# Attention exponentials of a two-layer graph network: one ScalarE operation, or eight with the row maximum as bias and the row sum accumulated

## The chip, the core and the metric

The kernel runs on one core of a Trainium2 chip. The metric is the device time of one execution in microseconds, the median of several runs.

## The reference, cut to what matters

There are 128 graphs of 64 nodes with 384 features and a random 0/1 adjacency matrix (one edge in sixteen). Two layers follow each other, each on a layer-normalised and clipped input and each with a residual. The first is attention; the change lies in it:

```python
q = x @ W1.T + b1
k = x @ W2.T + b2
att = jnp.einsum('bnd,bmd->bnm', q, k) / 28.0
dia_att = jax.nn.softmax(jnp.where(mask0, NEG, att), axis=2)
...
fusion_att = jax.nn.softmax(jnp.where(mask0, NEG, dia_att * prior_att), axis=2)
g_x1 = jnp.einsum('bnm,bmd->bnd', fusion_att, x) @ W3.T + b3
no_self_att = jax.nn.softmax(jnp.where(mask1, NEG, att), axis=2)
g_x2 = jnp.einsum('bnm,bmd->bnd', no_self_att, g_x1) @ W4.T + b4
return g_x1 + g_x2
```

So each score matrix is used in two softmaxes: `dia_att` over the edges (what is off them is masked) and `no_self_att` over the rest. Each needs a row maximum, an exponential and a row sum. A third exponential makes `fusion_att`. The second layer mixes neighbours' features in both directions of the edges, with its own weights.

## The kernel before

**Tiling.** Two graphs fill the 128 partitions, and four such pairs make one step: the kernel runs 16 steps, called turns, of eight graphs. A turn's scores are 128 rows by 4 pairs by 64 columns. Both softmaxes stand in one tile `a` of [128, 8, 64]: blocks 0 to 3 are the scores masked to the edges, blocks 4 to 7 those masked to the rest.

**Order.** There is no scheduler: each engine has a function `turn(t)` in which its order is written out by hand, and engines wait for each other by semaphores with counts. The steps are overlapped: within turn t the engines do the second half of step t, the attention of step t+1 (`n` in the code) and the normalisation of step t+2 (`m`). Turns 0 to 14 each hold the attention of the next step; step 0 has its attention in the preparation ahead of turn 0, beside the work on the weights. So what the change touches is run 16 times, 15 of them in turns. DMAs are issued by SyncE alone, ahead of use.

**The attention of a step, by engine and line.**
- TensorE makes the scores (`att_job`); ScalarE copies them to `sc` (`copy_scores`, L532).
- VectorE, `shift_scores`: multiply by the 0/1 mask (L737), add a large negative number where masked (L741), row maximum `amax` of eight blocks (L743), subtract it from `a` (L745).
- ScalarE, `exp_scores` (L538): one exponential over all 512 columns of `a`, with the scale `ATT_SCALE` as an immediate, into `e`. Ahead of it on ScalarE stand the four operations of `norm0` of step t+2 (L483), behind it `high_h(t+2, 0)` (L489), `exp_fusion` (L542), `high_h(t+2, 1)` and `copy_fT` (L546).
- VectorE meanwhile does `edge_rows` (L698), `mean_scales` (L704) and `result_self(t, 0)` (L798). Then `weights`: row sum `esum` (L751), its reciprocal `rsum` (L753), a product with the inverse degree (L755), and `z` (L757), the input of the third exponential. Then `result_adj(t, 0)` (L805), `off_edge_weights` into `An` (L764), `result_rev(t, 0)` (L812).
- VectorE, `fusion`: `zm` (L772), its sum, reciprocal and the weights `Fn` (L779). Then `result(t, 1)` and `result(t, 2)`, each of L798, L805 and L812.
- TensorE transposes `Fn` (L1077) and `An` (L1080) in `fT_job(n)`. Behind that it waits for `v_out` (L1200), a semaphore that `result_rev(t, 1)` raises as its second count in the turn, and goes on with `self_job(t, 3)`, whose first matmul is on `rank` and `drow`, `adj_job(3)`, `af_job(n)`, `hT_job(m)` and `rev_job(3)`; all accumulate in PSUM banks that VectorE empties in `result`. The next turn begins on TensorE with `yz_job`, on VectorE with `split_yz`.

VectorE's short steps of the attention count themselves on two semaphores: `v_a` (three a step) and `v_f` (eight a step), each waited for by the next step in line.

Of the kernel before, what the change touches and what calls it, by code (L numbers as in the profile page):

```python
# [34 lines left out]
ALU = mybir.AluOpType  # L35
ACT = mybir.ActivationFunctionType
AX = mybir.AxisListType

P = 128
GRAPHS, N, D = 128, 64, 384  # L40
TILES = 4
# [12 lines left out]
ATT_SCALE = 1.0 / (28.0 * H_SCALE * H_SCALE)  # L54
# [51 lines left out]
def build(nc, x, adj_lay, adj_nat, w12, w34, w1, cols, rows_in, wr, b3, b4, out):  # L106
# [4 lines left out]
    with ExitStack() as ctx:  # L111
        def sb(name, shape, dt=F32):
            return ctx.enter_context(nc.sbuf_tensor(name, shape, dt))

        def sem(name):
            return ctx.enter_context(nc.semaphore(name))
# [85 lines left out]
        a = sb("a", [P, 2 * TILES, N])  # L202
        e = sb("e", [P, 2 * TILES, N])
        amax = sb("amax", [P, 2 * TILES])
        esum = sb("esum", [P, 2 * TILES])
        rsum = sb("rsum", [P, 2 * TILES])
        rsd = sb("rsd", [P, TILES])
# [59 lines left out]
        s_exp = sem("s_exp")  # L267
# [21 lines left out]
        v_a = sem("v_a")  # L289
        v_f = sem("v_f")  # L290
# [182 lines left out]
        def _(act):  # L473
# [61 lines left out]

            def exp_scores(t):
                act.wait_ge(v_a, t.count(3, 3))
                nc.scalar.activation(e[:], a[:], ACT.Exp, scale=ATT_SCALE).then_inc(s_exp, 1)  # L538

            def exp_fusion(t):  # L540
                act.wait_ge(v_f, t.count(8, 5))
                nc.scalar.activation(zx[:], z[:], ACT.Exp).then_inc(s_zexp, 1)  # L542

            def copy_fT(t):
# [15 lines left out]
            def turn(t):  # L560
# [36 lines left out]
                if more:  # L597
                    exp_scores(n)
                if more2:
                    high_h(t.plus(2), 0)  # L600
                if more:
                    exp_fusion(n)
# [31 lines left out]
            act.wait_ge(v_scale[1], 6)  # L634
            high_weight("W3T", W3s, w34_in[2], 1, s_W3_hi)
            exp_scores(first)
            high_product("W34T", W34_bank, W34_full, 1, s_W34_hi, (0,))
            exp_fusion(first)
            high_product("W34T", W34_bank, W34_full, 1, s_W34_hi, (1, 2))
            norm0(Turn(0, 1))  # L640
# [12 lines left out]
        def _(dve):  # L653
# [80 lines left out]
            def shift_scores(t):  # L734

                dve.wait_ge(s_sc, t.count(1, 1))
                nc.vector.tensor_tensor(a[:].rearrange("p (m t) j -> p m t j", m=2),  # L737
                                        sc[:].unsqueeze(1).broadcast_to([P, 2, TILES, N]),
                                        mask[:].rearrange("p (m t) j -> p m t j", m=2), ALU.mult).then_inc(v_a, 1)
                dve.wait_ge(v_a, t.count(3, 1))  # L740
                nc.vector.tensor_tensor(a[:], a[:], neg[:], ALU.add).then_inc(v_a, 1)  # L741
                dve.wait_ge(v_a, t.count(3, 2))
                nc.vector.tensor_reduce(amax[:], a[:], AX.X, ALU.max).then_inc(v_f, 1)  # L743
                dve.wait_ge(v_f, t.count(8, 1))
                nc.vector.tensor_tensor(a[:], a[:], amax[:].unsqueeze(2).broadcast_to([P, 2 * TILES, N]),  # L745
                                        ALU.subtract).then_inc(v_a, 1)

            def weights(t):

                dve.wait_ge(s_exp, t.count(1, 1))  # L750
                nc.vector.tensor_reduce(esum[:], e[:], AX.X, ALU.add).then_inc(v_f, 1)  # L751
                dve.wait_ge(v_f, t.count(8, 2))
                nc.vector.reciprocal(rsum[:], esum[:]).then_inc(v_f, 1)  # L753
                dve.wait_ge(v_f, t.count(8, 3))
                nc.vector.tensor_tensor(rsd[:], rsum[:, 0:TILES], rdeg[:, 0], ALU.mult).then_inc(v_f, 1)  # L755
                dve.wait_ge(v_f, t.count(8, 4))
                nc.vector.tensor_tensor(z[:], e[:, 0:TILES], rsd[:].unsqueeze(2).broadcast_to([P, TILES, N]),  # L757
                                        ALU.mult).then_inc(v_f, 1)

# [9 lines left out]
            def fusion(t):  # L769

                dve.wait_ge(s_zexp, t.count(1, 1))
                nc.vector.tensor_tensor(zm[:], zx[:], edges[:], ALU.mult).then_inc(v_f, 1)  # L772
                dve.wait_ge(v_f, t.count(8, 6))
                nc.vector.tensor_reduce(fsum[:], zm[:], AX.X, ALU.add).then_inc(v_f, 1)
                dve.wait_ge(v_f, t.count(8, 7))
                nc.vector.reciprocal(frec[:], fsum[:]).then_inc(v_f, 1)
                dve.wait_ge(v_f, t.count(8, 8))
                for half in range(2):
                    last = nc.vector.tensor_tensor(Fn[:, :, half * N:(half + 1) * N], zm[:],  # L779
                                                   frec[:].unsqueeze(2).broadcast_to([P, TILES, N]), ALU.mult)  # L780
                last.then_inc(v_Fn, 1)
# [54 lines left out]
            def turn(t):  # L836
# [34 lines left out]
                if more:  # L871
                    shift_scores(n)
                    edge_rows(n)
                    mean_scales(n)
                result_self(t, 0)
                if more:
                    weights(n)
# [4 lines left out]
                if more:  # L882
                    fusion(n)
# [88 lines left out]
            for g in range(2):  # L972
                dve.wait_ge(s_h_hi, g + 1)
                nc.vector.tensor_tensor(h_parts[graph(1 - g), 0, :, g], h[graph(g)], h_parts[graph(g), 0, :, g],
                                        ALU.subtract).then_inc(h_lo_placed, 1)
                if g == 0:
                    largest(1)
                    shift_scores(first)
# [7 lines left out]
            edge_rows(first)  # L986
            norm0_stats(Turn(0, 1))
            weights(first)
            off_edge_weights(first)
            low_weight("W3T", W3s, 1, (s_W3_hi, 1), v_W3_lo)  # L990
            dve.wait_ge(bias_in, 32)
            nc.vector.tensor_tensor(bias0[:], bias0[:], b4bc[:], ALU.add).then_inc(v_bias, 1)
            fusion(first)
            dve.wait_ge(bias_full, 1)
            dve.wait_ge(v_bias, 1)
# [326 lines left out]
```

## Time and profile before

| what | value |
|---|---|
| median of 3 runs | 878.88 us |
| lowest and highest | 878.69 and 879.62 us |
| the profiled execution, its own time | 878.7 us |
| its span in the profile | 876.9 us |
| mean granted TensorE clock | 0.975 of full speed |

The profile is one execution. Times in it are microseconds from the start of the span; what lies outside the span is 1.8 us. PE is TensorE (its weight loads stand apart as PEld), DVE VectorE, ACT ScalarE, POOL GpSimd. A timeline line gives start, duration, engine, line of the kernel, operation, output and inputs with their shapes, and in brackets how long the engine had been idle before it and which operation ended that. An "x4" merges four operations that follow each other. TensorE's matmuls are pipelined and their ends are modelled, so their starts are what to read. A row that groups operations gives their busy time and the mean of one.

### The profile page before, as it was taken

How to read it: one execution, taken by the hardware profiler on the slowest of the kernel's cores; microseconds unless marked ns; L12 is line 12 of the kernel's file. 1: busy time of each engine (PE TensorE's matmuls, PEld its weight loads, DVE VectorE, ACT ScalarE, POOL GpSimd, SP SyncE). 2: the span in 40 equal slices, each digit the busy share in tenths (PEclk: the TensorE clock that was granted, in tenths of full speed). 3: DMA queues.
4: the chain of work that ended last, by engine and by line, in shares of the span. 5: the costliest groups of instructions: out<-in, count | busy, mean ns of one | idle time of the engine just before them, and what ended most of it. 6: DMA issues, size and time to landing. Idle time of an engine off the chain costs nothing.

```text
span 876.9 us, 16023 instructions
## 1 busy us (share of the span) xinstructions
PE 804.8 (92%) x5657; PEld 535.1 (61%) x5657; DVE 753.9 (86%) x1657; ACT 516.2 (59%) x809; POOL 294.6 (34%) x239
## 2 busy tenths in 40 slices
PE   7766998989989898999989999999989999899978
PEld 4453665656566566656656665666666566566644
DVE  6888988889898888889898888988888898888874
ACT  4364757565575756557575655757565575757250
POOL 3044343340524334052433405243340524334010
PEclk9967999999999999999999999999999999999999
DMA  9211030210203021020302002030210203000000
GB/s 332 68 37 36 10 101 1 75 34 28 83 10 99 0 75 32 27 81 9 99 0 86 22 27 81 9 99 0 78 30 27 81 9 99 0 37 1 33 4 37
DMA packets 24509, 43.74 MB, mean 50 GB/s; under 512 B 2400, under 2 KB 19104, under 8 KB 24480
## 3 DMA queue, kind: packets, MB, share of 16 engines
q1 hardware_dynamic: 24480, 43.37, 15.9%
q8 instruction: 17, 0.28, 0.1%
q14 instruction: 12, 0.10, 0.0%
HBM read 30.77 MB, written 12.58 MB: 49 GB/s over the span
## 4 chain that ended last, share of the span: by engine, by line
issue 35%; DVE 23%; PE 18%; POOL 17%; ACT 5%; POOLq 1%; DMA 1%; DVEq 0%; SPq 0%; ACTq 0%
PE bank L1039 16%; POOL h L431 9%; POOL rstd L418 5%; DVE yz_lo L826 5%; DVE h_parts L731 3%; POOL hT L449 3%; ACT h_parts L489 2%; DVE hT_lo L833 1%; DVE a L741 1%; DVE amax L743 1%; DVE esum L751 1%; PE bank L1051 1%; DVE a L737 1%; DVE yz_lo L818 1%; DVE z L757 1%
## 5 line engine op out<-in xcount | busy, mean ns | idle before, releaser
L431 POOL TENSOR_TENSOR h<-h,h_parts 64x1536 f32<-64x1536 f32 x30 | 94.6, 3153 | 290.3 <-PE bank L1051 278.8
L418 POOL TENSOR_TENSOR rstd<-ve,minus_half 128x1 f32<-128x1 f32 (+1 forms) x80 | 68.6, 862 | 247.9 <-DVE ve L720 224.5
L521 ACT ACTIVATE h<-x,nmr,rstd 128x384 f32<-128x384 f32 x64 | 45.3, 707 | 116.0 <-DVE nmr L725 115.8
L731 DVE TENSOR_TENSOR h_parts<-h,h_parts 64x384 f16<-64x384 f32 x128 | 85.8, 670 | 4.0
L442 POOL TENSOR_TENSOR x<-xin,bias 128x384 f32<-128x384 f32 x64 | 71.4, 1146 | 5.3 <-DVE bias L996 5.3
L1039 PE MATMUL bank<-W3T_hi,yz_hi 128*128 128x384 f16 x192 | 63.2, 329 | 8.8 <-DVE yz_lo L818 8.8
L1039 PE MATMUL bank<-WadjT_hi,yz_hi 128*128 128x384 f16 x192 | 63.3, 330 | 6.3 <-DVE yz_lo L826 6.3
L525 ACT ACTIVATE h_parts<-h 64x384 f16<-64x384 f32 x128 | 66.8, 522 | 3.6
L1039 PE MATMUL bank<-hT,tT 128*128 128x128 f32 x384 | 51.7, 296 | 16.1 <-ACT tT L504 16.1
L1039 PE MATMUL bank<-WselfT_hi,hT_hi 128*128 128x384 f16 x192 | 63.3, 330 | 0.0
L1039 PE MATMUL bank<-WadjT_hi,yz_lo 128*128 128x384 f16 x192 | 63.2, 329 | 0.0
L1039 PE MATMUL bank<-WadjT_lo,yz_hi 128*128 128x384 f16 x192 | 63.2, 329 | 0.0
L1039 PE MATMUL bank<-W3T_lo,yz_hi 128*128 128x384 f16 x192 | 63.2, 329 | 0.0
L1039 PE MATMUL bank<-W3T_hi,yz_lo 128*128 128x384 f16 x192 | 63.2, 329 | 0.0
L1039 PE MATMUL bank<-W34T_hi,yz_hi 128*128 128x384 f16 x192 | 63.2, 329 | 0.0
L1039 PE MATMUL bank<-W34T_lo,yz_hi 128*128 128x384 f16 x192 | 63.2, 329 | 0.0
L1039 PE MATMUL bank<-W34T_hi,yz_lo 128*128 128x384 f16 x192 | 63.1, 329 | 0.0
L1039 PE MATMUL bank<-WrevT_hi,yz_hi 128*128 128x384 f16 x192 | 62.6, 326 | 0.0
L826 DVE SCALAR_TENSOR_TENSOR yz_lo<-bank,yz_hi 128x512 f16<-128x512 f32 x96 | 61.8, 685 | 1.0
L1039 PE MATMUL bank<-WrevT_lo,yz_hi 128*128 128x384 f16 x192 | 62.6, 326 | 0.0
L1039 PE MATMUL bank<-WrevT_hi,yz_lo 128*128 128x384 f16 x192 | 62.6, 326 | 0.0
L1039 PE MATMUL bank<-WselfT_lo,hT_hi 128*128 128x384 f16 x192 | 62.6, 326 | 0.0
(173 smaller groups left out, 2192.6 us busy)
## 6 DMA issues: line engine op xcount, KB each, us to landing
xin<-in_x SPq DMA_DIRECT2D x16, 768.0 KB, 4.7
out<-x SPq DMA_DIRECT2D x64, 192.0 KB, 1.9
adj_l<-in_adj_lay SPq DMA_DIRECT2D x32, 256.0 KB, 3.9
adj_n<-in_adj_nat SPq DMA_DIRECT2D x16, 256.0 KB, 3.9
w34s<-in_w SPq DMA_DIRECT2D x3, 576.0 KB, 9.2
w1s<-in_w SPq DMA_DIRECT2D x3, 576.0 KB, 13.0
w12s<-in_w SPq DMA_DIRECT2D x3, 384.0 KB, 5.3
WrTs<-in_wr SPq DMA_DIRECT2D x1, 384.0 KB, 13.1
```

The source lines that it names most:

```text
L418: nc.gpsimd.tensor_tensor(rstd[:, ln, part], ve[:, ln, part], minus_half[:, part], ALU.pow).then_inc(signal, 1)
L431: nc.gpsimd.tensor_tensor(h[graph(g)], h[graph(g)], h_parts[graph(g), t.par, :, g], ALU.subtract).then_inc(g_h_lo, 1)
L442: nc.gpsimd.tensor_tensor(x1[:, t.par, i], xin[:, t.par, i], bias0[:], ALU.add).then_inc(g_xb, 1)
L449: nc.gpsimd.tensor_tensor(hT[:, c], hT_hi[:, c], hT_lo[:, c], ALU.add).then_inc(g_hT, 1)
L489: nc.scalar.activation(h_parts[graph(g), t.par, :, g], h[graph(g)], ACT.Copy).then_inc(s_h_hi, 1)
L521: nc.scalar.activation(h[:, i], x1[:, t.par, i], ACT.Relu, bias=nmr[:, 1, i:i + 1], scale=rstd[:, 1, i:i + 1]).then_inc(s_h2, 1)
L525: nc.scalar.activation(h2_parts[graph(g), i, g], h[graph(g), i], ACT.Copy).then_inc(s_h2_hi, 1)
L731: nc.vector.tensor_tensor(h2_parts[graph(1 - g), i, g], h[graph(g), i], h2_parts[graph(g), i, g], ALU.subtract).then_inc(v_h2_lo, 1)
L737: nc.vector.tensor_tensor(a[:].rearrange("p (m t) j -> p m t j", m=2), sc[:].unsqueeze(1).broadcast_to([P, 2, TILES, N]), mask[:].rearrang ...
L741: nc.vector.tensor_tensor(a[:], a[:], neg[:], ALU.add).then_inc(v_a, 1)
L826: nc.vector.scalar_tensor_tensor(out=yz_lo[:, k % C, part], in0=bank[J_AGG[k] % 8][:].rearrange("p (t i) -> p t i", t=2), scalar=AGG_SCALE ...
L1039: last = nc.tensor.matmul(to, lhsT, rhs, start=(k == 0), stop=(k == len(products) - 1))
```

## The change

A new tile `ashift` holds minus `ATT_SCALE` times the row maximum, [128, 8]. VectorE no longer subtracts the maximum from `a` but makes `ashift`. ScalarE runs eight exponentials, one for each block of 64 columns, with that block's column of `ashift` as bias, and each of them also accumulates its row sum into a column of `esum`. VectorE's row sum is gone. `v_f` counts seven a step instead of eight, and all counts behind it are one lower.

```diff
+        ashift = sb("ashift", [P, 2 * TILES])
...
             def exp_scores(t):
                 act.wait_ge(v_a, t.count(3, 3))
-                nc.scalar.activation(e[:], a[:], ACT.Exp, scale=ATT_SCALE).then_inc(s_exp, 1)
+                for k in range(2 * TILES):
+                    last = nc.scalar.activation(e[:, k], a[:, k], ACT.Exp, bias=ashift[:, k:k + 1], scale=ATT_SCALE,
+                                                accum_out=esum[:, k:k + 1])
+                last.then_inc(s_exp, 1)
...
             def exp_fusion(t):
-                act.wait_ge(v_f, t.count(8, 5))
+                act.wait_ge(v_f, t.count(7, 4))
...
                 nc.vector.tensor_reduce(amax[:], a[:], AX.X, ALU.max).then_inc(v_f, 1)
-                dve.wait_ge(v_f, t.count(8, 1))
-                nc.vector.tensor_tensor(a[:], a[:], amax[:].unsqueeze(2).broadcast_to([P, 2 * TILES, N]),
-                                        ALU.subtract).then_inc(v_a, 1)
+                dve.wait_ge(v_f, t.count(7, 1))
+                nc.vector.tensor_scalar(ashift[:], amax[:], -ATT_SCALE, None, ALU.mult).then_inc(v_a, 1)
 
             def weights(t):
 
                 dve.wait_ge(s_exp, t.count(1, 1))
-                nc.vector.tensor_reduce(esum[:], e[:], AX.X, ALU.add).then_inc(v_f, 1)
-                dve.wait_ge(v_f, t.count(8, 2))
                 nc.vector.reciprocal(rsum[:], esum[:]).then_inc(v_f, 1)
-                dve.wait_ge(v_f, t.count(8, 3))
+                dve.wait_ge(v_f, t.count(7, 2))
                 nc.vector.tensor_tensor(rsd[:], rsum[:, 0:TILES], rdeg[:, 0], ALU.mult).then_inc(v_f, 1)
...
```

What is left out are the other waits on `v_f`, with 8 replaced by 7 and the count lowered by one.

## Rows read from the trace of the kernel before

**Rows 1.** The page, part 1: busy time and share of the span by engine

```profile
PE 804.8 (92%) x5657; PEld 535.1 (61%) x5657; DVE 753.9 (86%) x1657; ACT 516.2 (59%) x809; POOL 294.6 (34%) x239
```

**Rows 2.** Waits, summed over the span: total us, times, longest

```profile
ACT fa_hi L546 <- PE bank L1077: 55.9, 16, 5.2
```

**Rows 3.** Timeline of VectorE in turn 6: start us, us, engine, line

```profile
407.47 0.69 DVE L743 TENSOR_REDUCE amax<-a 128x8 f32<-128x512 f32 x1
408.19 0.69 DVE L745 TENSOR_TENSOR a<-a,amax 128x512 f32<-128x512 f32 x1
...
409.75 0.67 DVE L751 TENSOR_REDUCE esum<-e 128x8 f32<-128x512 f32 x1
...
410.89 0.42 DVE L757 TENSOR_TENSOR z<-e,rsd 128x256 f32<-128x256 f32 x1
...
413.17 0.42 DVE L772 TENSOR_TENSOR zm<-zx,edges 128x256 f32<-128x256 f32 x1
...
416.40 0.62 DVE L812 SCALAR_TENSOR_TENSOR x<-bank,rdeg_h,x 128x384 f32<-128x384 f32 x1
...
424.15 0.62 DVE L812 SCALAR_TENSOR_TENSOR x<-bank,rdeg_h,x 128x384 f32<-128x384 f32 x1 [0.86 <-PE bank L1039]
```

**Rows 4.** Timeline of ScalarE in turn 6

```profile
404.49 2.50 ACT L483 ACTIVATE h<-xin,nmr,rstd 128x384 f32<-128x384 f32 x4
408.92 0.63 ACT L538 ACTIVATE e<-a 128x512 f32<-128x512 f32 x1 [1.93 <-DVE a L745]
409.46 1.47 ACT L489 ACTIVATE h_parts<-h 64x1536 f16<-64x1536 f32 x1
411.34 0.42 ACT L542 ACTIVATE zx<-z 128x256 f32<-128x256 f32 x1 [0.42 <-DVE z L757]
```

**Rows 5.** Timeline of TensorE in turn 6

```profile
416.69 0.60 PE L1080 MATMUL bank<-id,An 128*128 128x128 f32 x4
417.07 0.44 PE L1039 MATMUL bank<-rank,drow 128*128 128x384 f32 x1
```

**Rows 6.** Timelines of TensorE and VectorE in turns 0, 1 and 13

```profile
110.93 0.60 PE L1080 MATMUL bank<-id,An 128*128 128x128 f32 x4
111.29 0.42 PE L1039 MATMUL bank<-rank,drow 128*128 128x384 f32 x1
...
161.33 0.62 DVE L812 SCALAR_TENSOR_TENSOR x<-bank,rdeg_h,x 128x384 f32<-128x384 f32 x1
...
161.50 0.60 PE L1080 MATMUL bank<-id,An 128*128 128x128 f32 x4
162.01 0.45 PE L1039 MATMUL bank<-rank,drow 128*128 128x384 f32 x1
...
774.68 0.62 DVE L812 SCALAR_TENSOR_TENSOR x<-bank,rdeg_h,x 128x384 f32<-128x384 f32 x1
...
775.35 0.44 PE L1039 MATMUL bank<-rank,drow 128*128 128x384 f32 x1
```

**Rows 7.** Groups by line and shape, ScalarE and VectorE: busy us, mean ns | idle before

```profile
L504 ACT ACTIVATE tT<-bank,tb,pow 128x512 f32<-128x512 f32 x48 | 37.3, 779 | 21.3 <-PE bank L1039 20.0
L500 ACT ACTIVATE hT_hi<-bank 128x512 f16<-128x512 f32 x48 | 25.5, 603 | 1.0 <-PE bank L1051 1.0
...
L538 ACT ACTIVATE e<-a 128x512 f32<-128x512 f32 x16 | 10.1, 630 | 31.2 <-DVE a L745 31.2
...
L542 ACT ACTIVATE zx<-z 128x256 f32<-128x256 f32 x16 | 6.7, 417 | 9.6 <-DVE z L757 9.6
...
L691 DVE TENSOR_SCALAR degc<-deg 128x8 f32<-128x8 f32 x16 | 2.7, 172 | 0.5
```

**Rows 8.** Timelines of ScalarE and VectorE in the preparation

```profile
36.50 1.26 ACT L618 ACTIVATE W3T_hi<-w34s,up 128x1152 f16<-128x1152 f32 x1 [4.11 <-DVE down L985]
37.66 0.61 ACT L538 ACTIVATE e<-a 128x512 f32<-128x512 f32 x1
...
40.33 0.43 DVE L757 TENSOR_TENSOR z<-e,rsd 128x256 f32<-128x256 f32 x1
```

More of the change, by code:

```diff
@@ L743, in shift_scores @@
                 nc.vector.tensor_reduce(amax[:], a[:], AX.X, ALU.max).then_inc(v_f, 1)
-                dve.wait_ge(v_f, t.count(8, 1))
-                nc.vector.tensor_tensor(a[:], a[:], amax[:].unsqueeze(2).broadcast_to([P, 2 * TILES, N]),
-                                        ALU.subtract).then_inc(v_a, 1)
+                dve.wait_ge(v_f, t.count(7, 1))
+                nc.vector.tensor_scalar(ashift[:], amax[:], -ATT_SCALE, None, ALU.mult).then_inc(v_a, 1)
             def weights(t):
                 dve.wait_ge(s_exp, t.count(1, 1))
-                nc.vector.tensor_reduce(esum[:], e[:], AX.X, ALU.add).then_inc(v_f, 1)
-                dve.wait_ge(v_f, t.count(8, 2))
                 nc.vector.reciprocal(rsum[:], esum[:]).then_inc(v_f, 1)
-                dve.wait_ge(v_f, t.count(8, 3))
+                dve.wait_ge(v_f, t.count(7, 2))
                 nc.vector.tensor_tensor(rsd[:], rsum[:, 0:TILES], rdeg[:, 0], ALU.mult).then_inc(v_f, 1)
-                dve.wait_ge(v_f, t.count(8, 4))
+                dve.wait_ge(v_f, t.count(7, 3))
                 nc.vector.tensor_tensor(z[:], e[:, 0:TILES], rsd[:].unsqueeze(2).broadcast_to([P, TILES, N]),
@@ L772, in fusion @@
                 nc.vector.tensor_tensor(zm[:], zx[:], edges[:], ALU.mult).then_inc(v_f, 1)
-                dve.wait_ge(v_f, t.count(8, 6))
+                dve.wait_ge(v_f, t.count(7, 5))
                 nc.vector.tensor_reduce(fsum[:], zm[:], AX.X, ALU.add).then_inc(v_f, 1)
-                dve.wait_ge(v_f, t.count(8, 7))
+                dve.wait_ge(v_f, t.count(7, 6))
                 nc.vector.reciprocal(frec[:], fsum[:]).then_inc(v_f, 1)
-                dve.wait_ge(v_f, t.count(8, 8))
+                dve.wait_ge(v_f, t.count(7, 7))
                 for half in range(2):
```

## The prediction, made before the change was run

> **What bounds the kernel now.** I read the page first. VectorE is busy 86% of the span and TensorE 92% [rows 1], so no engine is full by itself, and the question is who waits for whom in one turn. I then laid the timelines of VectorE, ScalarE and TensorE side by side for turn 6, and compared the decisive spot in the other turns. The reader is to see a loop through two engines.
>
> From its first half, VectorE runs without a pause through `shift_scores`, `weights`, `off_edge_weights`, `fusion` and `result(t, 1)`. The last operation of that, the `result_rev` of tile 1 (L812), runs from 416.40 to 417.02 [rows 3]. TensorE's `self_job(t, 3)` has to wait for it (`v_out`, L1200): its first matmul, the one on `rank`, starts at 417.07, 0.05 us later [rows 5]. In turn 1 VectorE ends at 161.95 and the matmul starts at 162.01, in turn 13 the times are 775.30 and 775.35 [rows 6], and so it is in all 13 turns from 1 to 13. The list of waits shows no idle TensorE there, because the transposes ahead are still draining through it; but the matmul follows VectorE's end, not the transposes. The distance from the start of the transposes of `An` to that matmul is 0.51 us in turn 1, 0.38 in turn 6, and 0.36 in turn 0 [rows 5, 6], where the matmul came up behind the transposes. So TensorE loses 0.02 to 0.15 us here and is otherwise in balance with VectorE.
>
> From there on the order is TensorE's: `self_job(3)`, `adj_job(3)`, `af_job`, `hT_job`, `rev_job(3)`. VectorE then waits 0.86 us for `rev_job(3)` (L812 at 424.15) [rows 3], and with that result its long run of the next turn starts. **A delay of VectorE's chain ahead of 417 is thus a delay of the whole turn, microsecond for microsecond; a gain ahead of 417 is worth only what TensorE loses there.**
>
> **What is taken out.** The subtraction, 0.69 us, and the sum, 0.67 us [rows 3], 16 times each. In the subtraction's place VectorE makes `ashift` on 128x8; the nearest row is another tensor-scalar of 128x8, 172 ns [rows 7]. Taken alone, VectorE has 0.52 + 0.70 = 1.22 us less to do a turn. The change of the counts on `v_f` (7 for 8) adds no wait.
>
> **What is put in: E, the time of eight exponentials with bias and row sum.** No such operation is in the trace, so I build it from ScalarE's rows [rows 7].
> - 512 elements take 630 ns and 256 take 417: 0.83 ns an element, and 204 ns that every operation pays. For 64 elements that is 53 + 204 = 257 ns.
> - A column operand: `copy_tT` has two (scale and bias) and takes 779, `copy_hT` has none and takes 603, on the same shape. One costs 88 ns. So 345 ns for one exponential with its bias.
> - Operations that don't depend on each other overlap. Four of `norm0` take 2.50 us [rows 4]; by the terms above one takes 204 + 2 x 88 + 320 = 700 ns, so they follow each 0.60 us and overlap by 0.10.
> - Eight without the sum: 7 x 0.245 + 0.345 = 2.06 us, where one operation takes 0.63 now [rows 4].
> - The row sum has no row. From below it costs nothing (no gain is possible: the exponentials themselves stay). From above I let it be one more ScalarE operation for each exponential, of the 204 ns that the shortest one pays. If it overlaps with both neighbours, a pair takes 0.245 + 0.104 and E = 8 x 0.349 + 0.10 = 2.89. If it must first see its exponential's end, 0.449 a pair and 3.69. With no overlap at all, 8 x 0.549 = 4.39.
>
> I take 2.9, an accumulator read out as a short operation of the kind that the rows show, overlapping as theirs do, and keep 2.06 and 4.39 as ends.
>
> The Trainium skill, "ScalarE activation tables: per-element evaluation and per-set limits", section "What a function is on this engine", says that the results are added into an accumulator in the engine. That speaks for a step of its own that brings the sum to `esum`, and gives it no price; no run here shows it yet.
>
> **Where E lies.** `amax` ends at 408.16, the subtraction starts 0.03 later, and the exponential starts 0.04 after its end (408.88 to 408.92) [rows 3, 4]. So `ashift` runs 408.19 to 408.36, and the first exponential starts at 408.40; ScalarE is free by then, having waited 1.93 us [rows 4]. Behind it VectorE has only `edge_rows`, `mean_scales` and `result_self(t, 0)` before `weights` waits for the eighth exponential: they covered 0.63 us, and they don't cover E. After the sum's end (410.42), reciprocal, product and `z` took until 411.31, 0.89 us [rows 3]. Now they follow E directly: `z` ends at 408.40 + E + 0.89 = 409.29 + E. All up to `result_rev` of tile 1 follows `z` without a wait, so **the turn grows by d = E - 2.02 us**. Break-even is at E = 2.02, just under the cheapest E of the rows. At 2.9, d is 0.88.
>
> **What else moves, at nothing.** `high_h(t+2, 0)`, 1.47 us [rows 4], now ends near 409.85 + E, later than `z`, so `exp_fusion` starts there and ends at 410.3 + E. `zm`, which needs it, started 1.86 us after the end of `z` (413.17) [rows 3], so at 411.15 + E: 0.85 us of cover. If that went, `fusion` would be late by the excess. Behind it the second `high_h` moves too; next on ScalarE is `copy_fT`, which waits 55.9 us for TensorE over 16 times, 3.5 us each [rows 2], more than the shift of E - 1.15. TensorE's earlier waits for VectorE (`rev_job(2)`, `fT_job`) are followed by the one at `self_job(3)`, which is later and decides. No DMA is moved.
>
> **The preparation** has the sixteenth set. There ScalarE's `high_weight` waits for VectorE's `down` and the exponential comes behind it at 37.66; `z` ended at 40.76 [rows 8]. All is 0.52 earlier: exponentials from 37.14, `z` at 37.14 + E + 0.89 = 38.03 + E. The change is E - 2.73, +0.2 us at 2.9.
>
> **The sum.** 15 x (E - 2.02) + (E - 2.73) = 16 E - 33.0. At E = 2.9 that is +13.4 us. The profiled execution took 878.7 us about a span of 876.9, within 0.2 of the median 878.9, so the sum can be put on the median: 892.3 us.
>
> **The rivals.**
> - *The row sum must wait for its exponential, or the pairs don't overlap* (E 3.3 to 4.4). For it: the sum is complete only with the last element. Against it: independent neighbours do overlap here. E = 3.69 gives 26.0 us, 904.9; E = 4.39 gives 37.2, 916.1.
> - *The row sum is free* (E up to 2.17, where the sum above reaches 0.2%, some 1.8 us and about what a measurement can tell from no change). VectorE's 1.22 us then pay for the eightfold fixed cost. At E = 2.06 the sum is 0.0 us, so 878.9. For it: the row of VectorE's `amax`, where a reduction costs what an elementwise operation costs, 0.69 us [rows 3]. Against it: a separate output on another address. The Trainium skill, "ScalarE: Activation LUTs", section "What ACT_TABLE_LOAD costs", gives a column-bias operation's time and the overlap, and no surcharge for the accumulator output; an estimate from its figures is E = 7 x 240 + 333 ns = 2.01 us, and by that rule nothing is lost. The rows on the bias agree with it (88 ns for an operand, its figure is about 93).
> - *VectorE is the bound and its 1.22 us come back* (faster). If all else followed, 16 x 1.22 = 19.5 us would go. But TensorE's own work stands behind the `rank` matmul: at most 0.02 to 0.15 us a turn, so 0.3 to 2.0 us in 13 turns, and up to 1.2 in the preparation, taken as 2.3 together: 876.6. It decides only where E is under 2.02, which asks for exponentials cheaper than any of the rows' terms.
>
> **How the numbers follow.** Forecast (E 2.4 to 3.3): 0.50. Late row sum: 0.31. Row sum free: 0.11. Faster: 0.04. The 0.04 left, slower too, lies at E between 2.17 and 2.4. So slower by over 0.2% is 0.85, same 0.11, faster 0.04. The range leaves out the free row sum, the faster case and the end of the late row sum above E = 4.1 (0.03), together 0.18: from 16 x 2.2 - 33.0 = 2.2, 881, to 16 x 4.1 - 33.0 = 32.6, 912.
>
> **What would show it.** In the new profile: exponentials of 128x64 at L540 or so, 128 of them, near 0.34 us each, and either short operations between them or none; the eight from first start to last end 2.9 us; VectorE idle before `rsum`, released by ScalarE, about E - 0.9 us a turn; `z` ending 0.9 us later after `amax` than now; the `rank` matmul of `self_job(3)` still 0.05 us behind `result_rev` of tile 1, and now TensorE visibly idle before it; turns longer by d. Wrong it would be if VectorE reached `result_rev` of tile 1 no later than now, or if it did come later and the turn kept its length: then the loop is another than I read.

## The result, and the profile after

| | before | changed |
|---|---|---|
| median | 878.79 us (4 runs) | 891.89 us (4 runs) |
| lowest and highest | 878.68 and 879.62 | 890.59 and 893.34 |
| ratio | | 1.0147, interval 1.013 to 1.0165 |
| the profiled execution and its span | 878.7, 876.9 | 893.34, 891.5 |

The changed kernel is 13.1 us slower. A second measurement, beside other runs of the kernel before, has a ratio of 1.011 (below). The forecast was 892.3 us.

The busy times on the page, to be read beside [rows 1]:

```profile
PE 808.9 (91%) x5657; PEld 535.3 (60%) x5657; DVE 736.4 (83%) x1641; ACT 548.4 (62%) x1049; POOL 294.5 (33%) x239
```

VectorE has become idler (753.9 to 736.4 us) and ScalarE busier (516.2 to 548.4), which is what the change was to do, and the kernel is slower. The two new groups of ScalarE, by line and shape (busy us, mean ns | idle time before):

```profile
L540 ACT ACTIVATE e<-a,ashift 128x64 f32<-128x64 f32 x128 | 42.6, 334 | 23.4 <-DVE ashift L749 23.4
...
L540 ACT ACTIVATION_READ_ACCUMULATOR e<-a,ashift 128x1 f32 x128 | 23.9, 187 | 0.0
```

There are the 128 exponentials, 334 ns each, and behind each a second instruction that the source doesn't show: the read of the accumulator, 187 ns. This is the row sum's way from the engine to `esum`. Turn 6 on ScalarE, answering to [rows 4]:

```profile
417.16 0.35 ACT L540 ACTIVATE e<-a,ashift 128x64 f32<-128x64 f32 x1 [1.41 <-DVE ashift L749]
417.41 0.19 ACT L540 ACTIVATION_READ_ACCUMULATOR e<-a,ashift 128x1 f32 x1
417.50 0.33 ACT L540 ACTIVATE e<-a,ashift 128x64 f32<-128x64 f32 x1
...
419.73 0.19 ACT L540 ACTIVATION_READ_ACCUMULATOR e<-a,ashift 128x1 f32 x1
...
421.19 0.40 ACT L546 ACTIVATE zx<-z 128x256 f32<-128x256 f32 x1
```

The read starts 0.25 us after its exponential and the next exponential 0.09 us after the read, so pairs follow each 0.33 us, and from the first start to the last end it takes 419.92 - 417.16 = 2.76 us: this is E. VectorE in the same turn, answering to [rows 3]:

```profile
416.23 0.69 DVE L747 TENSOR_REDUCE amax<-a 128x8 f32<-128x512 f32 x1
416.95 0.17 DVE L749 TENSOR_SCALAR ashift<-amax 128x8 f32<-128x8 f32 x1
...
417.47 0.61 DVE L799 SCALAR_TENSOR_TENSOR x<-bank,down,x 128x384 f32<-128x384 f32 x1
419.95 0.20 DVE L754 RECIPROCAL rsum<-esum 128x8 f32<-128x8 f32 x1 [1.87 <-ACT e L540]
...
420.38 0.43 DVE L758 TENSOR_TENSOR z<-e,rsd 128x256 f32<-128x256 f32 x1
...
422.66 0.41 DVE L773 TENSOR_TENSOR zm<-zx,edges 128x256 f32<-128x256 f32 x1
...
425.89 0.62 DVE L813 SCALAR_TENSOR_TENSOR x<-bank,rdeg_h,x 128x384 f32<-128x384 f32 x1
...
433.65 0.62 DVE L813 SCALAR_TENSOR_TENSOR x<-bank,rdeg_h,x 128x384 f32<-128x384 f32 x1 [0.86 <-PE bank L1040]
```

`amax` ends at 416.92. `ashift` takes 0.17 us, `edge_rows`, `mean_scales` and `result_self` are done by 418.08, and then VectorE stands for 1.87 us until the last read. `z` ends at 420.81, 3.89 us after `amax`; before it was 3.15. All that follows is as close-packed as before, so `result_rev` of tile 1 ends 0.74 us later than it would have, at 426.51. TensorE, answering to [rows 5]:

```profile
425.44 0.60 PE L1081 MATMUL bank<-id,An 128*128 128x128 f32 x4
426.56 0.44 PE L1040 MATMUL bank<-rank,drow 128*128 128x384 f32 x1 [0.52 <-DVE x L813]
```

The `rank` matmul follows at 426.56, 0.05 us behind VectorE as before, but now 1.12 us behind the start of the transposes and visibly idle for 0.52. Behind that VectorE waits the same 0.86 us for `rev_job(3)`. In the list of waits (total us, times, longest) two new ones stand beside the one of [rows 2]:

```profile
ACT fa_hi L550 <- PE bank L1078: 40.1, 16, 4.5
...
DVE rsum L754 <- ACT e L540: 29.2, 16, 1.9
...
PE bank L1040 <- DVE x L813: 7.9, 15, 0.6
```

**The sum over turns.** From the `rank` matmul of `self_job(3)` in turn 0 to that of turn 13 it was 775.35 - 111.29 = 664.06 us before and is 789.74 - 115.83 = 673.91 now: 9.85 us in 13 turns, 0.76 a turn. With turns 0 and 14, 15 x 0.75 = 11.2 us. The rest of the difference between these two executions lies ahead of the attention. First the kernel before, then the changed one, on VectorE:

```profile
30.93 0.69 DVE L737 TENSOR_TENSOR a<-sc,mask 128x512 f32<-128x512 f32 x1
```

```profile
34.69 0.69 DVE L741 TENSOR_TENSOR a<-sc,mask 128x512 f32<-128x512 f32 x1
...
44.11 0.42 DVE L758 TENSOR_TENSOR z<-e,rsd 128x256 f32<-128x256 f32 x1
```

The first operation of `shift_scores` starts at 34.69, against 30.93 in the kernel before: 3.8 us, before anything that the change touches has run. From there to `z` it is 9.42 us, and 9.40 before. In the executions profiled below, this first operation came anywhere between 30.96 and 35.70 us, in kernels with and without the change; in a second one of the changed kernel at 32.27. So the start varies by microseconds where the kernel is the same. In the late profile a DMA is part of it:

```profile
9.87 5.83 PE L1227 MATMUL bank<-w12s 128*128 128x384 f32 x12 [2.02 <-DMA w12s<-in_w]
```

TensorE waits 2.02 us here for the weights, and VectorE's first operation on `xin` starts at 8.12 us. In the kernel before and in the second profile of the changed one TensorE has no such wait, and `xin` is used first at 6.04 and 5.91 us. The rest of the 3.8 us stays open. Comparisons below therefore give the time from turn 0 to turn 13 beside the ratio.

### The profile page after: what moved, and what is told of

The parts are those of the page before. It is cut to its first block, busy times and chain, and to the rows that moved or that the text cites. A ratio compares the mean times of both kernels' runs of the same rounds, so it can differ in the third digit from the quotient of the medians.

```text
span 891.5 us, 16277 instructions
## 1 busy us (share of the span) xinstructions
PE 808.9 (91%) x5657; PEld 535.3 (60%) x5657; DVE 736.4 (83%) x1641; ACT 548.4 (62%) x1049; POOL 294.5 (33%) x239
## 4 chain that ended last, share of the span: by engine, by line
issue 35%; DVE 21%; POOL 17%; PE 15%; ACT 10%; DMA 1%; POOLq 1%; SPq 0%; DVEq 0%; ACTq 0%
PE bank L1040 14%; POOL h L432 8%; POOL rstd L419 5%; DVE yz_lo L827 5%; ACT e L540 4%; ACT h_parts L490 4%; POOL hT L450 3%; DVE h_parts L735 3%; DVE hT_lo L834 2%; DVE a L745 1%; DVE amax L747 1%; DVE a L741 1%; DMA w12s<-in_w 1%; DVE yz_lo L819 1%; PE bank L1227 1%
```

## The experiments

Each kernel was profiled once; runs sent together share a chip and the runs of the kernel before on it (medians there: 880.71 for the first four, 881.39 for the next four, 881.03 for the last three). This table, worked out from the timelines as above, is what the verdicts rest on; "amax to z" is from end to end, in turn 5 or 6. Where turns differ by 0.1 us or so, TensorE's clock has a part in it, as the rows of `no_row_sum` show.

| kernel | amax to z, us | `rank`, turn 0 to turn 13 | us a turn against before | median, ratio (interval) |
|---|---|---|---|---|
| before | 3.15 | 664.06 | | |
| changed | 3.89 | 673.91 | +0.76 | 891.89, 1.0147 (1.013 to 1.0165) |
| after_again | 3.88 | 672.95 | +0.68 | 890.82, 1.011 (1.009 to 1.0131) |
| no_row_sum | 3.15 | 665.73 | +0.13 | 880.47, 0.9997 (0.9982 to 1.0011) |
| pad_ahead | 3.75 | 670.57 | +0.50 | 890.04, 1.01 (1.0084 to 1.0117) |
| pad_behind | 3.15 | 664.08 | 0.00 | 881.99, 1.0022 (1.0003 to 1.0041) |
| bias_alone | 3.87 | 673.08 | +0.69 | 891.55, 1.0113 (1.0082 to 1.0143) |
| sum_alone | 3.66 | 669.85 | +0.45 | 886.41, 1.0068 (1.0043 to 1.0094) |
| fill | 3.89 | 664.07 | 0.00 | 880.99, 1.0002 (0.9985 to 1.0019) |
| split | 2.53 | 665.42 | +0.10 | 881.07, 1.0 (0.9984 to 1.0016) |
| fill_before | 4.60 | 668.90 | +0.37 | 887.92, 1.0083 (1.0057 to 1.0109) |
| masks_late | 3.88 | 634.80 | -2.25 | 851.58, 0.9657 (0.9635 to 0.9679) |
| masks_late_before | 3.15 | 635.53 | -2.19 | 851.24, 0.9647 (0.9622 to 0.9671) |

### The changed kernel again (after_again)

> The changed kernel once more, for its spread and for the start. The loop theory: between the rank matmul of self_job(3) in turn 0 and in turn 14 the time is again 724.7 us (714.2 in the kernel before), 0.75 us a turn, in every run; what differs from run to run stands ahead of turn 0. Rival: the change also makes the start late (the first multiply of the scores came at 34.69 us in the changed kernel's profile, at 30.93 before), then it comes late here too, by over 3 us. If the late start was chance, the profile has it anywhere between 31 and 35 us and the median is near 891.

The pause and E are the same, the turns 0.68 us longer, the first multiply at 32.27. The late start of the first profile did not come back. The interval of this pair, 1.009 to 1.0131, and that of the first, 1.013 to 1.0165, hardly meet; 15 turns of 0.68 to 0.76 us are 10.2 to 11.4 us, 1.2 to 1.3%, between them.

### Without the row sums (no_row_sum)

```diff
-                    last = nc.scalar.activation(e[:, k], ..., scale=ATT_SCALE, accum_out=esum[:, k:k + 1])
+                    last = nc.scalar.activation(e[:, k], ..., scale=ATT_SCALE)
...
+            nc.vector.memset(esum[:], 1e20).then_inc(v_pad, 1)
```

> Leaves out the row sums: eight exponentials with their bias, no accumulator output, and a constant in esum. The theory that E, from the first exponential to the last read-out (2.76 us in the changed kernel), sets the loss as 16 x (E - 2.02): without the read-outs E is 7 x 0.24 + 0.33 = 2.0 us, the turn as long as before the change, 877 to 880 us, so the read-outs are the whole of the loss. Rival, that the loss lies in the eight exponentials themselves or in what ScalarE does later (the read-outs overlap the exponentials and cost nothing): stays near 890.

The kernel leaves out the row sums: `esum` holds one constant throughout. ScalarE and TensorE in turn 5:

```profile
357.26 2.02 ACT L541 ACTIVATE e<-a,ashift 128x64 f32<-128x64 f32 x8 [1.41 <-DVE ashift L749]
```

```profile
365.56 0.60 PE L1083 MATMUL bank<-id,An 128*128 128x128 f32 x4
365.93 0.44 PE L1042 MATMUL bank<-rank,drow 128*128 128x384 f32 x1
```

E is 2.02 us, the forecast's break-even to the last digit, `amax` to `z` is back at 3.15, and the `rank` matmul stands 0.37 us behind the transposes, as before the change (0.38). Level with the kernel before, 0.9997. So the eight fixed costs are just paid for by what VectorE saves, and the reads of the accumulator, 8 x 0.093 us, are the loss.

The 0.13 us a turn that are left are something else: TensorE's clock. Here are slices of turns 5 and 6. A line gives the slice, its length, the busy time (and instructions) of PE, PEld, DVE, ACT and POOL, and then the granted clock, the DMA share and GB/s:

```profile
341.00:345.00 4.00, 2.60 (x21) 1.26 (x18) 3.31 (x12) 2.30 (x5) 0.91 (x1) 1.00 0.00 0
345.00:349.00 4.00, 3.47 (x31) 3.47 (x32) 3.37 (x9) 3.92 (x8) 3.56 (x4) 1.00 0.00 0
392.00:396.00 4.00, 2.46 (x20) 1.20 (x18) 3.35 (x12) 2.30 (x5) 0.91 (x1) 1.00 0.00 0
396.00:400.00 4.00, 3.48 (x17) 3.48 (x18) 3.32 (x10) 3.88 (x8) 3.48 (x4) 0.57 0.00 0
```

At the same place of the turn the granted clock is 1.00 in turn 5 and 0.57 in turn 6, for most of the slice at 1.2 GHz instead of 2.4; TensorE had been busy 2.46 us of the 4 ahead. From `rank` to `rank`, turn 6 took 51.55 us and turn 5 50.86. The same slices through turns 1 to 13 of all these kernels bear it out: the turns with a granted clock below 1.00 in some slice are exactly those that are 0.3 to 0.7 us longer than such turns are otherwise (in the kernel before they alternate between 50.9 and 51.1 us, and these take 51.6). The kernel before has three, this one seven, the changed kernel three and two when it ran again; `split` has eight, `fill` five, `pad_behind` four, `bias_alone` and `fill_before` two, `pad_ahead` and `sum_alone` one, the two `masks_late` kernels none. Four more of some 0.5 us in 13 turns are about 0.15 us a turn, about the 0.13 that are left here. What decides which turn it is stays open.

### One more VectorE operation, ahead of the spot or behind it (pad_ahead, pad_behind)

```diff
+            def extra(t):
+                nc.vector.tensor_tensor(pad[:], neg[:], neg[:], ALU.add).then_inc(v_pad, 1)
...
                 if more:
+                    extra(n)          # pad_ahead
                     weights(n)
...
                 result(t, 1)
+                if more:
+                    extra(n)          # pad_behind
                 result(t, 2)
```

> The kernel before, with one extra VectorE operation (128x512, its output unused) between result_self(0) and weights in turns 0 to 14; ScalarE unchanged. The loop theory: VectorE comes about 0.61 us later to result_rev of tile 1 (0.69 us, less the overlap with its neighbour), TensorE's rank matmul follows it, and each of 15 turns grows by that: 878.8 + 9 = 888, between 886 and 890. Rival, that the loss of the changed kernel comes through ScalarE's longer work: no more than 1 us.

> The same extra VectorE operation, one tile's result later, behind result_rev of tile 1. The loop theory: VectorE waits for TensorE three times a turn behind that (0.39, 0.90 and 0.86 us), so the operation is hidden: within 0.5 us of 878.8. Rival, that VectorE as a whole is the bound, so that any work costs what it takes: 888, as with the operation ahead.

Ahead, on VectorE and TensorE in turn 5:

```profile
363.21 0.68 DVE L792 TENSOR_TENSOR pad<-neg 128x512 f32<-128x512 f32 x1
363.81 0.68 DVE L753 TENSOR_REDUCE esum<-e 128x8 f32<-128x512 f32 x1
...
370.46 0.62 DVE L817 SCALAR_TENSOR_TENSOR x<-bank,rdeg_h,x 128x384 f32<-128x384 f32 x1
```

```profile
370.16 0.60 PE L1086 MATMUL bank<-id,An 128*128 128x128 f32 x4
371.13 0.44 PE L1045 MATMUL bank<-rank,drow 128*128 128x384 f32 x1 [0.38 <-DVE x L817]
```

The operation pushes `esum` by 0.60 us; `result_rev` ends at 371.08 and the matmul starts at 371.13, 0.97 us behind the transposes, as in the changed kernel and with ScalarE as it was. Behind:

```profile
367.89 0.62 DVE L817 SCALAR_TENSOR_TENSOR x<-bank,rdeg_h,x 128x384 f32<-128x384 f32 x1
368.43 0.68 DVE L792 TENSOR_TENSOR pad<-neg 128x512 f32<-128x512 f32 x1
...
373.51 0.69 DVE L787 SCALAR_TENSOR_TENSOR fa_lo<-bank,fa_hi 128x512 f16<-128x512 f32 x1 [0.58 <-ACT fa_hi L556]
```

```profile
368.18 0.60 PE L1087 MATMUL bank<-id,An 128*128 128x128 f32 x4
368.56 0.44 PE L1046 MATMUL bank<-rank,drow 128*128 128x384 f32 x1
```

`result_rev` of tile 1 ends at 368.51, the matmul starts at 368.56, and the extra operation comes after it; VectorE's next wait for ScalarE's `fa_hi`, 0.90 us before, has shrunk to 0.58. The turn is not longer by a hundredth. The same work costs 0.50 us a turn at one place and nothing a few operations later, so the spot that the forecast named is the one that decides. The ratio of `pad_behind`, 1.0022, is not in the turns, and from turn 13 to the end of the span it is 101.55 us in both kernels; in the profiled execution the start was late by 2.7 us (first multiply at 33.63). In `pad_ahead` `amax` to `z` grew by 0.60 as expected, the turns by 0.50 only: the kernel before has three turns with the lower clock, this one has one, which makes about 0.1 a turn.

### One half of the change at a time (bias_alone, sum_alone)

```diff
 bias_alone, against the changed kernel:
-                    last = nc.scalar.activation(e[:, k], ..., bias=ashift[:, k:k + 1], scale=ATT_SCALE, accum_out=...)
+                    last = nc.scalar.activation(e[:, k], ..., bias=ashift[:, k:k + 1], scale=ATT_SCALE)
...
+                nc.vector.tensor_reduce(esum[:], e[:], AX.X, ALU.add).then_inc(v_f, 1)
 sum_alone, against the changed kernel:
-                nc.vector.tensor_scalar(ashift[:], amax[:], -ATT_SCALE, None, ALU.mult).then_inc(v_a, 1)
+                nc.vector.tensor_tensor(a[:], a[:], amax[:]..., ALU.subtract).then_inc(v_a, 1)
...
-                    last = nc.scalar.activation(e[:, k], a[:, k], ACT.Exp, bias=ashift[:, k:k + 1], scale=ATT_SCALE,
+                    last = nc.scalar.activation(e[:, k], a[:, k], ACT.Exp, scale=ATT_SCALE,
```

> Only the maximum goes to ScalarE: eight exponentials with bias and no accumulator output, VectorE sums the rows as before. The loop theory, from amax's end to z's end: 0.24 to the first exponential, 2.01 for eight, 0.03, 0.70 for the sum and 0.86 behind it, 3.84 us (3.15 before the change, 3.88 with it); each turn 0.69 us longer, together with the preparation 16 x 0.69 = 11 us. Rival, that a shorter ScalarE queue and no read-outs bring most of the loss back: under 4 us.

> Only the sum goes to ScalarE: VectorE subtracts the maximum as before, eight exponentials without bias operand, each with its read-out. By the loop theory a pair follows each 0.333 - 0.09 = 0.24 us, eight take 2.03; from amax's end to z's end 0.76 + 2.03 + 0.03 + 0.86 = 3.68 us, 0.53 more than before the change; 16 x 0.53 = 8.5 us. Rival, that a read-out costs its own 0.19 us and isn't covered by the next exponential without the bias: a pair takes 0.33 and the loss is 16 x 1.2 = 20 us.

In the turns both came as the loop has it: +0.69 us a turn (0.69 expected) and +0.45 (0.53 expected; `amax` to `z` grew by 0.51, and two turns fewer than before have the lower clock, some 0.1 us a turn). The median of `sum_alone` is 5.0 us over its kernel before, where 8.5 were expected and the turns give some 7; that difference is not explained. ScalarE's groups in `sum_alone`:

```profile
L540 ACT ACTIVATE e<-a 128x64 f32<-128x64 f32 x128 | 30.8, 241 | 31.9 <-DVE a L749 31.9
...
L540 ACT ACTIVATION_READ_ACCUMULATOR e<-a 128x1 f32 x128 | 23.8, 186 | 0.0
```

Without the bias an exponential is 93 ns shorter (241 for 334), the read the same. A VectorE sum kept costs the turn about as much (0.70 us) as eight reads (0.74); neither half is a gain by itself.

### Filling VectorE's pause (fill, split, fill_before)

```diff
 fill, and the same in fill_before:
+                result_adj(t, 0)
+                result_rev(t, 0)
                 if more:
                     weights(n)
-                result_adj(t, 0)
-                if more:
                     off_edge_weights(n)
-                result_rev(t, 0)
-                if more:
                     fusion(n)
 split:
-                last.then_inc(s_exp, 1)
+                    if k % TILES == TILES - 1:
+                        last.then_inc(s_exp, 1)
...
-                nc.vector.reciprocal(rsum[:], esum[:]).then_inc(v_f, 1)
+                nc.vector.reciprocal(rsum[:, 0:TILES], esum[:, 0:TILES]).then_inc(v_f, 1)
...
             def off_edge_weights(t):
+                dve.wait_ge(s_exp, t.count(2, 2))
+                nc.vector.reciprocal(rsum[:, TILES:], esum[:, TILES:]).then_inc(v_r, 1)
+                dve.wait_ge(v_r, t.count(1, 1))
```

> The changed kernel with one move on VectorE: result_adj and result_rev of tile 0 stand ahead of weights, in the time in which VectorE waits for the eight exponentials (1.87 us in the changed kernel). The loop theory: amax's end to z's end stays at 3.88 us, but what stands between z and result_rev of tile 1 is 1.06 us shorter, more than the 0.74 lost; TensorE then reaches the rank matmul later than VectorE, 0.36 us behind the transposes of An in every turn, and the loop from turn 0 to turn 14 is 713.4 us, 0.05 a turn under the kernel before: level with it within 0.2%, some 11 us faster than the changed kernel. Rival, that ScalarE's load or exp_fusion, now waited for, sets the turn: it stays over 885.

> The changed kernel with the signal of the exponentials given twice, after the fourth and after the eighth: VectorE's reciprocal, product and z take the four blocks of the edges while ScalarE does the other four, and the reciprocal of those follows ahead of An (one more operation, 0.24 us). The loop theory: amax's end to z's end is 0.24 + 1.43 + 0.03 + 0.84 = 2.5 us, z to result_rev of tile 1 0.24 longer; with 0.4 us to spare TensorE is first again, the loop is 713.4 us, level with the kernel before. Rival, that zx (behind all eight exponentials and high_h on ScalarE) is late for zm: up to 0.5 us a turn slower than before.

> The same move of result_adj and result_rev of tile 0 ahead of weights, in the kernel before the change. There VectorE has no pause ahead of weights (the exponential ended at 409.55, VectorE was busy until 409.83), so the move only changes the order of the same work: the loop from turn 0 to turn 14 stays at 714 us, time within 0.2% of the kernel before. Rival, that the order as such is worth something (TensorE gets the banks of tile 0 earlier): over 2 us faster, and then the level result of the changed kernel with this move hides a loss.

VectorE and TensorE in turn 6 of `fill`:

```profile
411.63 0.62 DVE L806 SCALAR_TENSOR_TENSOR x<-bank,rdeg_h,x 128x384 f32<-128x384 f32 x1
412.35 0.62 DVE L813 SCALAR_TENSOR_TENSOR x<-bank,rdeg_h,x 128x384 f32<-128x384 f32 x1
413.39 0.20 DVE L754 RECIPROCAL rsum<-esum 128x8 f32<-128x8 f32 x1 [0.42 <-ACT e L540]
...
418.31 0.62 DVE L813 SCALAR_TENSOR_TENSOR x<-bank,rdeg_h,x 128x384 f32<-128x384 f32 x1
```

```profile
418.78 0.60 PE L1079 MATMUL bank<-id,An 128*128 128x128 f32 x4
419.14 0.42 PE L1038 MATMUL bank<-rank,drow 128*128 128x384 f32 x1
```

Two results now stand in the pause, and 0.42 us of it are left. `result_rev` of tile 1 ends at 418.93 and the `rank` matmul comes 0.21 us after that, 0.36 behind the transposes: TensorE is the later one, as in turn 0 of the kernel before [rows 6]. The loss is gone, with every exponential and read in place (E is the same). `split` gives the same in another way: `z` no longer waits for the last four exponentials. Both are level with the kernel before and not better, as the at most 0.15 us a turn had said.

`fill_before` missed: 1.0083 where no change was expected. In `fill` the rows show why. `result_self`, `result_adj` and `result_rev` of one tile each need the one before and start 0.72 us apart (411.63 to 412.35). An operation that doesn't need the one ahead of it starts sooner: the extra one in `pad_behind` 0.54 us behind `result_rev` (367.89 to 368.43), and so it was with `weights` and `off_edge_weights` between the results. By that, moving two of them together costs an estimated 2 x (0.72 - 0.54) = 0.36 us a turn, and 0.37 was measured. In `fill` the pause swallows that.

### A version that beats both (masks_late, masks_late_before)

`pad_behind` had shown free time on VectorE. The masks of the next step's scores are work that can go there:

```diff
-                if more:
+                if isinstance(t.it, int) and t.index == 0:
                     masks(n)
...
                 result(t, 1)
+                if more2:
+                    masks(m)
                 result(t, 2)
```

The diff shows the move of the masks, which both kernels have; turn 0 keeps its own. `masks_late` is the changed kernel and has the move of `fill` as well; `masks_late_before` is the kernel before, without that move.

> The changed kernel with the move of tile 0's results, and with the five operations of masks for step t+2 behind result(t, 1) instead of those for step t+1 ahead of residual0 (turn 0 keeps its own). Ahead of residual0 they take 4.1 us of VectorE's run (429.47 to 433.60 in the kernel before), 1.1 us for each of the first three; behind result(t, 1) GpSimd is idle and VectorE waits for TensorE, and in the preparation, with GpSimd idle, the same three took 0.3 to 1.25 us. The loop theory: they are hidden there, VectorE's run up to result_rev of tile 1 is shorter, until TensorE's x1_job is what residual0 waits for: about 2 us a turn over 14 turns, 850 us, between 843 and 862. Rival, that they are as long there (4.1 us against some 3.2 us of room) and push rev_job: 870 or more.

> The kernel before the change with masks moved in the same way, results of tile 0 where they were. The loop theory: the same gain as with the changed kernel, since one exponential or eight, with the pause filled, is then no longer in the turn's sum: within 3 us of the run above. Rival, that the shorter VectorE work of the changed kernel (0.6 us a turn) counts once VectorE bounds the turn more: the changed one is 5 us or more faster.

VectorE in the kernel before, and GpSimd at that time:

```profile
429.47 1.08 DVE L681 CAST mask<-adj_n 128x256 f32<-128x256 int32 x1
430.58 1.13 DVE L683 TENSOR_SCALAR mask<-mask 128x256 f32<-128x256 f32 x1
431.63 1.24 DVE L684 TENSOR_SCALAR neg<-mask 128x256 f32<-128x256 f32 x1
432.79 0.28 DVE L685 TENSOR_SCALAR neg<-mask 128x256 f32<-128x256 f32 x1
```

```profile
429.25 3.47 POOL L449 TENSOR_TENSOR hT<-hT_hi,hT_lo 128x512 f32<-128x512 f16 x3 [0.23 <-POOL h L431]
```

While GpSimd joins `hT` (429.25 to 432.72), each of the three operations takes 1.1 to 1.2 us; the fourth, of the same size, starts after GpSimd is done and takes 0.28. The preparation, which the expectation above takes as free of GpSimd, shows the same in small:

```profile
17.57 3.38 POOL L449 TENSOR_TENSOR hT<-hT_hi,hT_lo 128x512 f32<-128x512 f16 x3 [7.78 <-DVE hT_lo L675]
```

```profile
19.84 1.25 DVE L681 CAST mask<-adj_n 128x256 f32<-128x256 int32 x1
```

GpSimd joins `hT` there until 20.95. The cast that starts beside it takes 1.25 us and ends at 21.09; the three operations behind it take 0.29 us each. In `masks_late`, between the results, with GpSimd idle:

```profile
407.95 0.28 DVE L685 CAST mask<-adj_n 128x256 f32<-128x256 int32 x1
...
408.68 0.28 DVE L689 TENSOR_SCALAR neg<-mask 128x256 f32<-128x256 f32 x1
...
424.91 0.62 DVE L716 SCALAR_TENSOR_TENSOR x<-bank,down,x 128x384 f32<-128x384 f32 x1 [0.84 <-PE bank L1040]
```

The same four take 0.28 or 0.29 us each. And `residual0`, which was behind the masks before, now waits 0.84 us for TensorE, so at that place VectorE's work no longer sets the time. The turn is 2.25 us shorter, some 0.1 of it because no turn has the lower clock; the time is 851.58 us, 0.9657 of the kernel before. `masks_late_before`, with one exponential and VectorE's sum, has 851.24: with the masks moved, the change (together with the move of `fill`) is worth nothing either way.

## Why the prediction was right

- **The loop.** Named in the forecast: VectorE's run to `result_rev` of tile 1, `self_job(3)` behind it, `rev_job(3)`, VectorE again, and no slack for a delay ahead of the spot. The 0.05 to 0.06 us between VectorE's end and the `rank` matmul is there in all 15 turns of the changed kernel, and `pad_ahead` and `pad_behind` show it without ScalarE.
- **E.** The exponential with bias was put at 345 ns and has 334; the row sum was taken as one more short operation of 204 ns overlapping with both neighbours, and is an instruction of 187 ns that does. A pair was put at 0.349 us and takes 0.333, E at 2.89 to 2.9 and it is 2.76. The ends 2.06 (`no_row_sum` has 2.02) and 4.39 held.
- **Break-even at 2.02.** `no_row_sum` ran with just that E, and the turn's attention was as long as before, 3.15 us.
- **The sum.** 16 x 2.76 - 33.0 gives 11.2 us. The loop has 11.2 us, the median 13.1 and in the second measurement 10.1. The forecast's 13.4 was thus some 2 us over in the term of E, and the first median is about as much over the loop. The one profiled execution behind that median started late; the other three have no profile. So a part of the agreement is luck.
- **The preparation** was to change by E - 2.73, 0.03 us for the measured E; from the first multiply to `z` it is 0.02.
- **The cover of `zm`.** `zx` ended at 421.59, `zm` started at 422.66: covered, as forecast, and `copy_fT` still waits 40.1 us for TensorE over 16 times.
- **The rivals.** The late row sum asked for pairs without overlap; they overlap on both sides. The free row sum was half right: without the reads nothing is lost (`no_row_sum`), and the reads are the loss. The estimate from the Trainium skill, "ScalarE: Activation LUTs", section "What ACT_TABLE_LOAD costs", was 2.01 us for eight exponentials with a bias, and 2.02 was measured; the page has no price for the read. VectorE's 1.22 us coming back: `fill` and `split` give VectorE its time and stay level, since TensorE is next at 0.02 to 0.15 us: in `fill` its matmul starts 0.36 us behind the transposes and 0.21 us after VectorE was done.

## What to carry to other kernels

Before moving work from a full engine to an idle one, look at what waits for it. Here a single operation of 0.63 us and a sum became a chain of sixteen short ones on ScalarE, each of which pays its fixed time, and the engine that was relieved stood waiting for the last. If such a change is wanted for other reasons, put independent work into the wait, or signal the first half early; either made it free here. And the place of an operation can matter more than its existence: the same VectorE operation cost 0.50 us a turn ahead of a hand-over and nothing behind it, and three of the masks' operations took four times as long beside GpSimd.

## What was not expected of the hardware

- An accumulator output is a second instruction in the trace, 187 ns, of which 93 ns add to a stream of exponentials with bias (2.76 us for eight, 2.02 without).
- Three VectorE operations of 128x256 in fp32 with one tensor input took 1.1 to 1.2 us beside a GpSimd tensor-tensor operation, and 0.28 to 0.29 without it. The Trainium skill, "Perfetto Trace Analysis", section "Optimizing Scalar/DVE Operations", says that GpSimd and VectorE share a read port into SBUF; the rows agree, though they do not show the port itself.
- TensorE's granted clock fell in some turns and not in others with the same order of work (0.57 over a slice of 4 us, above). Such a turn is some 0.5 us longer, and their number, none to eight of 13, differs from kernel to kernel.
- A VectorE result that needs the one ahead of it started 0.72 us after it, an independent operation 0.54 us; a reorder of equal work cost 0.37 us a turn.
